# The stage between two transformer layers dissolved: FFN and second-attention queries placed inside the attention rounds

## The chip, the cores and the metric

The kernel runs on one core of a Trainium2 chip. The metric is device microseconds (us) of the whole kernel; lower is better. The engines are TensorE (PE, with its weight loads PEld), VectorE (DVE), ScalarE (ACT), GpSimd (POOL) and SyncE (SP, which only issues transfers here). Each engine takes its instructions in the order in which they are written and waits at semaphores.

## The reference

```python
# x: 4 batches x 512 tokens x 128; ctx: 4 x 77 x 128; 16 heads of 8
x = x + attention0(layernorm(x), ctx, tau, delta)   # softmax((q.k * tau + delta) / sqrt(8)) v, then Wo
x = x + V2(U2(gelu(V1(U1(layernorm(x))) + b1))) + b2   # low-rank FFN, rank 32, 512 hidden
x = x + attention1(layernorm(x), ctx, tau, delta)   # other weights, same context
x = x + moe(layernorm(x))   # 8 experts 128 -> 512 -> 128, the best 2 of each token
```

All is fp32. Every batch depends on itself alone up to the routing of the experts: FFN of batch b needs attention 0 of batch b, attention 1 of batch b needs its FFN.

## The kernel before

The unit of work is a **round** r, the attention of one batch in one layer: r = 0 to 3 are the batches of layer 0, r = 4 to 7 those of layer 1. A round has 8 **steps** p of two heads each. A list `SCHEDULE` of named items sets the order; PE, ACT and DVE each walk through the whole list and do their own part of every item, so an item's place in it is its place in three queues. POOL and SP have orders of their own, written out by hand.

The items of attention, in the order in which one batch needs them:

- `stats`, `apply` n: layer norm number n (0 to 3 for layer 0, 4 to 7 for the FFN of batch n - 4, 8 to 11 for layer 1, 12 to 15 for the experts). DVE makes the statistics, POOL the reciprocal root (`norm`), then DVE (if n is in `ON_VECTOR`) or ACT writes `xn`. `biased` on POOL prepares `xb`, x plus a bias, for the residual.
- `tr`, `xt`: PE transposes `xn`, ACT drains it. `q`, `qh`, `ql`: the query product, its high part (ACT) and its low part (DVE). SP then spreads them over the partitions of `qs` by transfers (`spread_q`).
- `a`: 16 products per round for the maxima of scores, each reduced by DVE into `maxima`. `mt`, `mx`: PE transposes the maxima, ACT drains them, SP puts them into `qs` (`spread_max`). The first `scores` of a round waits for that transfer.
- `scores`, `exp`: two heads a step, PE into one of three `sc` banks, ACT into `probs`. `values` c: four heads times v into the bank `nd`, emptied by ACT in `evac`.
- `nt`, `norm` (r, half), `bt`, `ot`, `o`, `resid`: transposes, normalisation on DVE, transpose, drain on ACT, output product, residual on DVE.
- `k`, `kh`, `kl`, `v`: keys of a layer, values of a batch.

The FFN of a batch is `ftr` (transpose), `fp` (first product, ACT drain to `pstack`, DVE subtracts for the low part), `hidden` (four products, four gelus on ACT), `fq` (back to rank 32, DVE copy), `fo` (output product, DVE adds to x). Small results share two rings of two banks: `ring`, and `mring` for the names in `ON_MAX_RING`. Bank after bank is given out in the order of `SCHEDULE`, and a product waits until the bank two uses back is drained.

`SCHEDULE` is a prologue `BEFORE_0`, the four rounds of layer 0, the list `BETWEEN`, the four rounds of layer 1, and `LATE`. Inside the rounds of a layer the maxima of round r + 1 and the query of round r + 2 are done beside round r (`mt` of r + 1 in step 5). `BETWEEN` holds the FFNs of all batches but their first two steps, the norms of layer 1, the queries of rounds 4 and 5, all maxima of round 4. The routing of batches 0 and 1 to experts (`ROUTE_AT`: tile, transpose, logits, exp, choose, count, place, then POOL scatters rows) lies in rounds 6 and 7, that of 2 and 3 in `LATE`. Then come 40 blocks of expert products in 5 turns of 8.

In `hidden` the four products use the three `sc` banks and `nd`, which no round uses at that time.

## Time and profile before

| | us |
|---|---|
| median of 3 runs (lowest to highest) | 380.85 (380.74 to 384.52) |
| profiled execution, its own time | 383.63 |
| its span | 381.7 |
| PE busy | 296.6 (78%) |
| DVE busy | 199.1 (52%) |
| ACT busy | 187.6 (49%) |
| POOL busy | 134.9 (35%) |

Prologue to the first exp 31.9 us, rounds 0 to 3 to 99.9, the stage between to 165.2, rounds 4 to 7 to 231.9, routing tail to 277.5, experts and end to 381.7. Busy times are averages over these stages; each has its own limit. The mean granted clock of PE over the span is 0.889 of 2.4 GHz.

### The profile page before, as it was taken

The page shows a single profiled execution, that of the slowest core. Times are in us where ns is not written, and L with a number is a line of the kernel's source. Part 1 is how long each engine was busy: PE and PEld are TensorE (multiplying, and loading weights), DVE is VectorE, ACT ScalarE, POOL GpSimd, SP SyncE. Part 2 cuts the span into 40 slices and gives each one's busy share as a digit, 9 for nine tenths or more (in the row PEclk, how much of TensorE's full clock was granted, in tenths as well). Part 3 has the DMA queues.
Part 4 walks back from the last instruction along what each step waited for, and adds up shares of the span by engine and source line. Part 5 has one row for each costly group of instructions (what it writes and reads, how often), then busy time and mean ns, then how long its engine had stood idle before and what let it go on. Part 6 is the DMA issues. An engine that isn't in the chain of part 4 may idle for free.

```text
span 381.7 us, 6642 instructions
## 1 busy us (share of the span) xinstructions
PE 296.6 (78%) x1678; PEld 192.4 (50%) x1679; DVE 199.1 (52%) x677; ACT 187.6 (49%) x446; POOL 134.9 (35%) x181
## 2 busy tenths in 40 slices
PE   7877788988757768488888985845959999999930
PEld 3444244533324335253444442533459998899920
DVE  7676454846425355354646376457324455555515
ACT  7114676676473150237666873320016676677730
POOL 5662520214205010504001117767603544545540
PEclk9999999999997785559999998675969999999985
DMA  7422110139000210102100001101321222222117
GB/s 245 139 83 86 51 58 31 51 99 445 37 0 2 86 45 10 36 1 88 61 29 1 5 3 59 39 33 62 117 56 52 63 75 66 73 66 67 44 54 310
DMA packets 17847, 27.95 MB, mean 73 GB/s; under 512 B 3809, under 2 KB 11018, under 8 KB 17546
## 3 DMA queue, kind: packets, MB, share of 16 engines
q1 hardware_dynamic: 14906, 21.82, 16.7%
q0 software_dynamic: 2352, 5.14, 3.9%
q10 hardware_dynamic: 560, 0.65, 0.6%
q8 instruction: 12, 0.20, 0.2%
q14 instruction: 17, 0.14, 0.1%
HBM read 13.77 MB, written 7.21 MB: 55 GB/s over the span
## 4 chain that ended last, share of the span: by engine, by line
PE 56%; DVE 17%; POOL 8%; issue 7%; ACT 7%; DMA 3%; SPq 0%; DVEq 0%; ACTq 0%; POOLq 0%
PE mring L1201 10%; PE sc L1209 10%; PE nd L1153 6%; PE sc L1140 6%; PE mring L1129 6%; DVE maxima L890 5%; POOL sorted_rows L600 4%; PE ring L1118 3%; PE ring L1248 2%; DVE xn L850 2%; PE sc L1227 2%; PE ring L1162 2%; ACT probs L702 2%; DVE ln_stats L838 2%; PE ring L1194 1%
## 5 line engine op out<-in xcount | busy, mean ns | idle before, releaser
L702 ACT ACTIVATE probs<-sc 77x512 f32<-77x512 f32 x128 | 68.5, 590 | 37.0 <-PE sc L1140 36.7
L890 DVE TENSOR_REDUCE maxima<-mring 128x4 f32<-128x308 f32 x128 | 56.3, 474 | 44.9 <-PE mring L1129 42.3
L804 ACT ACTIVATE probs<-mring,e_b 128x128 f32<-128x128 f32 x160 | 45.8, 368 | 49.8 <-PE mring L1201 49.7
L688 POOL DMA_INDIRECT results<-probs,goes_to x40 | 39.9, 998 | 53.7 <-ACT probs L794 53.1
L1129 PE MATMUL mring<-ka,qs 128*128 128x308 f32 x128 | 44.9, 407 | 12.0 <-DVE maxima L890 10.5
L606 POOL TENSOR_SCALAR ln_var<-ln_mv 128x4 f32<-128x4 f32 x16 | 3.9, 241 | 141.1 <-DVE ln_mv L841 140.8
L1140 PE MATMUL sc<-qs,ka 128*77 128x512 f32 x128 | 48.7, 456 | 3.6 <-ACT probs L702 3.6
L1209 PE MATMUL sc<-w,probs 128*128 x320 | 44.7, 284 | 0.7 <-ACT probs L804 0.7
L1201 PE MATMUL mring<-xs,hid 128*128 128x128 f32 x320 | 44.5, 284 | 0.4 <-DVE hid L1059 0.4
L1129 PEld LDWEIGHTS mring<-ka,qs 128*128 128x128 f32 x128 | 26.3, 211 | 36.1 <-DVE maxima L890 22.2
L1201 PEld LDWEIGHTS mring<-xs,hid 128*128 128x128 f32 x320 | 40.5, 199 | 1.3 <-DVE hid L1059 0.7
L1209 PEld LDWEIGHTS sc<-w,probs 128*128 128x128 f32 x320 | 39.5, 194 | 1.5 <-issue 1.1
L600 POOL DMA_INDIRECT sorted_rows<-hid,slots x32 | 31.4, 980 | 21.1 <-DVE slots L1015 12.5
L1153 PE MATMUL nd<-probs,vm 128*32 128x512 f32 x256 | 35.0, 618 | 3.3 <-ACT nds L728 1.6
L1054 DVE COPY xs<-ring 128x128 f32<-128x128 f32 x40 | 11.6, 291 | 44.1 <-PE ring L1194 44.0
L1227 PE MATMUL sc<-zeros 128*128 128x512 f32 x58 | 30.7, 675 | 1.4 <-DVE zeros L1079 1.4
L1140 PEld LDWEIGHTS sc<-qs,ka 128*77 128x77 f32 x128 | 17.4, 151 | 21.6 <-ACT probs L702 16.9
L1059 DVE COPY hid<-w 128x512 f32 x40 | 17.4, 435 | 4.4 <-PE mring L1201 2.2
L1227 PEld LDWEIGHTS sc<-zeros 128*128 128x128 f32 x58 | 12.1, 220 | 14.3 <-issue 13.1
L1118 PE MATMUL ring<-ident,xn 128*128 128x128 f32 x48 | 8.0, 292 | 13.1 <-DVE xn L850 6.7
L794 ACT ACTIVATE probs<-probs,hid 128x128 f32<-128x128 f32 x40 | 16.6, 415 | 1.6 <-DVE probs L1065 1.5
L1194 PE MATMUL ring<-ident,hid 128*128 128x128 f32 x40 | 11.5, 287 | 5.4 <-DMA hid<-sorted_rows 3.5
(140 smaller groups left out, 404.3 us busy)
## 6 DMA issues: line engine op xcount, KB each, us to landing
qs<-qh SPq DMA_DIRECT2D x16, 256.0 KB, 2.4
w<-in_w SPq DMA_DIRECT2D x2, 2048.0 KB
hid<-sorted_rows SPq DMA_DIRECT2D x40, 72.0 KB, 1.8
qs<-ql SPq DMA_DIRECT2D x8, 256.0 KB, 2.4
...
results<-probs,goes_to POOLq DMA_INDIRECT x40, 2.3
```

The lines of the kernel that those rows point to most:

```text
L600: pool.indirect_dma_start(out=sorted_rows, out_offset=bass.IndirectOffsetOnAxis(ap=to, axis=0), in_=xm[:, b % 2, t], in_offset=None).then_ ...
L688: pool.indirect_dma_start(out=results, out_offset=bass.IndirectOffsetOnAxis(ap=goes_to[:, u:u + 1], axis=0), in_=ys[:, u], in_offset=None) ...
L702: nc.scalar.activation(probs[0:CTX, g % PROB_SLOTS], sc[0:CTX, g % SC_BANKS], ACT.Exp).then_inc(exp_done, 1)
L804: ins = nc.scalar.activation(ht[:, u % 2, i], mring[:, u % 2, 128 * i:128 * i + 128], ACT.Relu, bias=e_b1[:, bass.ds(e[u] * FF_BLOCKS + i, ...
L890: drains(nc.vector.tensor_reduce(maxima[:, r % 2, t, c::GROUPS], src, AX.X, ALU.max), "a", r, i)
L1118: ins = nc.tensor.transpose(bank(*u)[:, 128 * t:128 * t + 128], src[:, t], ident[:])
L1129: fills(nc.tensor.matmul(bank("a", r, i)[:, 0:PER_GROUP * CTX], qs[:, r % Q_SLOTS, c, 128 * t:128 * t + 128], ka[:, r % KA_SLOTS, c], star ...
L1140: nc.tensor.matmul(sc[0:CTX, g % SC_BANKS], ka[:, r % KA_SLOTS, c, CTX * j:CTX * j + CTX], qs[:, r % Q_SLOTS, c], start=True, stop=True).t ...
L1153: ins = nc.tensor.matmul(nd[32 * j:32 * j + 32], vm[:, b, c, j], probs[:, (HEADS * r + PER_GROUP * c + j) % PROB_SLOTS], start=(c % 2 == 0 ...
L1201: ins = nc.tensor.matmul(mring[:, u % 2, 128 * i:128 * i + 128], w1_own[:, u % 2, 128 * i:128 * i + 128], xs[:, u % 2], start=True, stop=True)
L1209: ins = nc.tensor.matmul(sc[:, u % 2, 0:DIM], ht[:, u % 2, i], w2[:, bass.ds(e * FF + i * DIM, DIM)], start=(i == 0), stop=(i == FF_BLOCKS ...
L1227: nc.tensor.matmul(sc[:, 0], zeros[:, 0:128], zeros[:], start=True, stop=True)
```

## The change

`BETWEEN` is gone. Round r = 2 to 5 now carries the FFN of batch r - 2, one item per step (`ftr` in step 0, `fp` 1, `hidden` 2, `fq` 3, `fo` 4). Round r = 3 to 6 carries the norm output, query and maxima of round r + 1 (`tr` in step 0, `q` 1, `ql` 2, maxima in steps 3 to 6, `mt` in step 7). Norm statistics stand in steps 5 and 6, `apply` in step 7. The four hidden products go through `ring` and `mring` alternately (`hr`, `hm`), `fq` and `fo` through `ring`. After each `hidden` ACT loads the table of exp again. The norms 10 and 11 go from ACT to DVE. Keys of layer 1 are made in round 1. SP's order follows, with the small expert tensors loaded in the prologue and the two large weights in quarters. POOL does, per batch, keys, two norms, two bias additions. The routing of batch 0 begins in round 5 and that of batch 1 is a step or two earlier.

```diff
-ON_MAX_RING = ("a", "mt", "fq", "fo")
+ON_MAX_RING = ("a", "mt", "hm")
+A_LATER = {3: range(0, 4), 4: range(4, 8), 5: range(8, 12), 6: range(12, 16)}
-ON_VECTOR = (0, 1, 2, 4, 5, 6, 7, 8, 9)
+ON_VECTOR = (0, 1, 2, 4, 5, 6, 7, 8, 9, 10, 11)
-NORM_ORDER = [*range(7), 8, 7, *range(9, 4 * BATCH)]
+NORM_ORDER = [0, 1, 2, 3, 4, 8, 5, 9, 6, 10, 7, *range(11, 4 * BATCH)]
...
-BETWEEN = [("values", 3, 3), ("evac", 3, 1), ("fp", 2), ("hidden", 0), ("nt", 3, 1), ("norm", 3, 1), ("bt", 3), ("fq", 0), ("hidden", 1),
...
 def round_step(r, p):
+    f, first = r - 2, r == 0
+    ffn, attends = 0 <= f < BATCH, BATCH - 1 <= r < ROUNDS - 1
+    ahead = r + 2 < BATCH
     items = [("scores", r, 2 * p), ("scores", r, 2 * p + 1), ("exp", r, 2 * p), ("exp", r, 2 * p + 1)]
+    if r + 1 < BATCH and p in A_NEXT:
         items += tiles_of(r + 1, A_NEXT[p])
+    if attends and p in A_LATER:
+        items += tiles_of(r + 1, A_LATER[p])
+    if p == 0:
+        items += [("ftr", f)] if ffn else []
+        items += [("tr", r + 1), ("xt", r + 1)] if attends else []
+        items += [("q", r + 2)] if ahead else []
+    elif p == 1:
+        items += [] if first else [("values", r - 1, 3), ("evac", r - 1, 1)]
+        items += [("fp", f)] if ffn else []
+        items += [("q", r + 1), ("qh", r + 1)] if attends else []
+        items += [("qh", r + 2)] if ahead else []
+    elif p == 2:
+        items += [("ql", r + 1)] if attends else []
+        items += [("ql", r + 2)] if ahead else []
+        items += [("hidden", f)] if ffn else []
+    elif p == 3:
         items += [("values", r, 0)]
+        items += [] if first else [("nt", r - 1, 1), ("norm", r - 1, 1)]
+        items += [("fq", f)] if ffn else []
+    elif p == 4:
+        items += [] if first else [("bt", r - 1), ("ot", r - 1)]
+        items += [("fo", f)] if ffn else []
+    elif p == 5:
+        items += [("mt", r + 1), ("mx", r + 1)] if r + 1 < BATCH else []
         items += [("values", r, 1)]
+        items += [] if first else [("o", r - 1), ("resid", r - 1)]
+        items += [("stats", 2 * BATCH + f)] if ffn else []
+    elif p == 6:
         items += [("evac", r, 0)]
-    if p == 7:
+        items += [("stats", BATCH + r - 1)] if 0 < r <= BATCH else []
+    elif p == 7:
+        items += [("mt", r + 1), ("mx", r + 1)] if attends else []
         items += [("values", r, 2)]
-    if p in A_AFTER_NEXT and after:
+        items += [("apply", 2 * BATCH + f)] if ffn else []
+        items += [("nt", r, 0), ("norm", r, 0)]
+        items += [("apply", BATCH + r - 1)] if 0 < r <= BATCH else []
+    if p in A_AFTER_NEXT and ahead:
         items += tiles_of(r + 2, A_AFTER_NEXT[p])
-    if p == 7 and not following:
-        items += [("nt", r, 0), ("norm", r, 0)]
...
-SCHEDULE = BEFORE_0 + layer_rounds(0) + BETWEEN + layer_rounds(1) + LATE
+SCHEDULE = BEFORE_0 + [item for r in range(ROUNDS) for p in range(STEPS) for item in round_step(r, p)] + LATE
...
+        def h_use(b, i):
+            return "hr" if i % 2 == 0 else "hm", b, i
...
             spread_k(1)
+            load_experts(2)
             spread_max(3)
-            sp.dma_start(offset[:, 0], io["regions"]).then_inc(moe_in, 16)
+            load_experts(2)
+            spread_q(4)
+            spread_max(4)
             sp.dma_start(sorted_rows[EXPERTS * REGION:, :], io["pad_rows"][EXPERTS * 128:]).then_inc(pads_sent, 16)
-            spread_q(4)
             spread_q(5)
-            spread_max(4)
+            spread_max(5)
+            load_experts(2)
             spread_q(6)
+            spread_max(6)
+            load_experts(2)
             spread_q(7)
             spread_max(7)
...
+            for b in range(BATCH):
+                keys_for(BATCH + b)
+                norm(2 * BATCH + b)
+                if b + 1 < BATCH:
+                    norm(BATCH + b + 1)
+                biased(2 * BATCH + b)
+                if b + 1 < BATCH:
+                    biased(BATCH + b + 1)
...
                     b, = which
                     for i in range(FF_BLOCKS):
-                        act.wait_ge(h_ready, FF_BLOCKS * b + i + 1)
+                        wait_full(act, *h_use(b, i))
...
+                        drains(nc.scalar.activation(hid[:, b % 2, i], bank(*h_use(b, i)), ACT.Gelu_apprx_tanh,
+                                                    bias=b1[:, i:i + 1]), *h_use(b, i))
+                    stage("exp table")
...
-                if r == BATCH and h == 0:
-                    pe.wait_ge(h_done, FF_BLOCKS * BATCH)
...
-                        nc.tensor.matmul(hbank(i), v1s[0:96, 128 * i:128 * i + 128], pstack[0:96, b % 3],
-                                         start=True, stop=True).then_inc(h_ready, 1)
+                        wait_bank(pe, *h_use(b, i))
+                        fills(nc.tensor.matmul(bank(*h_use(b, i)), v1s[0:96, 128 * i:128 * i + 128], pstack[0:96, b % 3],
+                                               start=True, stop=True), *h_use(b, i))
```

PE at the start of round 4, before. The first row is the last transposes of `BETWEEN`; L1129 is a maxima product (of round 5), L1140 a score, L1248 a query, L1153 the values.

```order
L1118 MATMUL ring<-ident,xn 128x128 x4
L1289 MATMUL ring<-wv,ctx_t 77x128
L1129 MATMUL mring<-ka,qs 128x308 x6
L1140 MATMUL sc<-qs,ka 77x512 x2
L1129 MATMUL mring<-ka,qs 128x308 x3
L1248 MATMUL ring<-xt,wq 128x512
L1140 MATMUL sc<-qs,ka 77x512 x2
L1129 MATMUL mring<-ka,qs 128x308 x2
L1140 MATMUL sc<-qs,ka 77x512 x2
L1129 MATMUL mring<-ka,qs 128x308
L1140 MATMUL sc<-qs,ka 77x512 x2
```

The same place now, behind round 4's first two scores. L1106 are the transposes of `ftr` and `tr`, L1286 is `fp`, L1234 `q`, L1294 `hidden`, L1117 a maxima product, L1126 a score.

```order
L1106 MATMUL ring<-ident,xn 128x128 x8
L1126 MATMUL sc<-qs,ka 77x512 x2
L1139 MATMUL nd<-probs,vm 32x512 x4
L1286 MATMUL ring<-xt,u 128x512
L1234 MATMUL ring<-xt,wq 128x512
L1126 MATMUL sc<-qs,ka 77x512 x2
L1294 MATMUL ring<-pstack,v1s 128x512
L1294 MATMUL mring<-pstack,v1s 128x512
L1294 MATMUL ring<-pstack,v1s 128x512
L1294 MATMUL mring<-pstack,v1s 128x512
L1126 MATMUL sc<-qs,ka 77x512 x2
L1117 MATMUL mring<-ka,qs 128x308 x4
```

The FFN's and the query's first products now stand among the scores, and the maxima, which were the next round's from the start, come behind the hidden products.

ACT at the start of round 4, before: L702 is an exp, L708 `qh`, L741 an `apply`.

```order
L702 ACTIVATE probs<-sc 77x512 x4
L708 ACTIVATE qh<-ring,bqs 128x512
L702 ACTIVATE probs<-sc 77x512 x4
L741 ACTIVATE xn<-x,ln_shift,ln_rstd 128x128
L702 ACTIVATE probs<-sc 77x512 x2
L741 ACTIVATE xn<-x,ln_shift,ln_rstd 128x128 x2
L702 ACTIVATE probs<-sc 77x512 x2
```

And now, from step 1 on, behind the drains of `ftr` and `tr`: L689 is an exp, L715 `evac`, L747 the drain of `fp`, L695 `qh`, L754 the gelus, L737 the load of exp's table.

```order
L715 ACTIVATE nds<-nd 128x512
L747 ACTIVATE pstack<-ring 96x512
L695 ACTIVATE qh<-ring,bqs 128x512
L689 ACTIVATE probs<-sc 77x512 x2
L754 ACT_TABLE_LOAD
L754 ACTIVATE hid<-ring,small 128x512
L754 ACTIVATE hid<-mring,small 128x512
L754 ACTIVATE hid<-ring,small 128x512
L754 ACTIVATE hid<-mring,small 128x512
L737 ACT_TABLE_LOAD
L737 ACTIVATE nothing<-minus_half 1x1
L689 ACTIVATE probs<-sc 77x512 x4
```

Between exps 5 and 6 stand two table loads and four gelus.

DVE in the last steps of round 3, now: L878 is a maxima reduction, L859 the residual, L826 and L829 statistics, L921 `v`, L838 an apply, L847 and L850 the normalisation.

```order
L878 TENSOR_REDUCE maxima<-mring 128x4 x4
L859 TENSOR_TENSOR x<-ring,xb 128x512
L826 BN_STATS ln_stats<-x 128x6 x4
L829 BN_AGGR ln_mv<-ln_stats 128x2 x4
L878 TENSOR_REDUCE maxima<-mring 128x4 x4
L826 BN_STATS ln_stats<-x 128x6 x4
L829 BN_AGGR ln_mv<-ln_stats 128x2 x4
L921 TENSOR_TENSOR vm<-ring,wide 77x2x4x8 x2
L838 TENSOR_SCALAR xn<-x,ln_mv,ln_rstd 128x128 x4
L847 RECIPROCAL rden<-ring 128x32
L850 TENSOR_TENSOR otok<-ring,rden 128x16x16
L838 TENSOR_SCALAR xn<-x,ln_mv,ln_rstd 128x128 x4
```

Two sets of statistics and two applies stand around the last four reductions of the round. Before, the same two norms stood in `BETWEEN`, with no reductions between them:

```order
L871 TENSOR_TENSOR x<-ring,xb 128x512
L951 TENSOR_TENSOR x<-mring,xb 128x512
L838 BN_STATS ln_stats<-x 128x6 x4
L841 BN_AGGR ln_mv<-ln_stats 128x2 x4
L838 BN_STATS ln_stats<-x 128x6 x4
L841 BN_AGGR ln_mv<-ln_stats 128x2 x4
L946 COPY q<-mring 128x512
L850 TENSOR_SCALAR xn<-x,ln_mv,ln_rstd 128x128 x4
```

## Rows read from the trace of the kernel before

**Rows 1.** Windows by stage: PE, PEld, DVE, ACT, POOL busy (x), PEclk, DMA, GB/s.

```profile
49.79:67.34 17.55, 15.54 (x91) 8.22 (x90) 9.39 (x22) 11.48 (x22) 0.45 (x1) 1.00 0.13 47
67.34:84.58 17.24, 15.42 (x94) 8.27 (x92) 10.98 (x32) 11.93 (x23) 4.62 (x7) 1.00 0.19 54
84.58:99.90 15.32, 12.46 (x78) 5.81 (x76) 9.47 (x33) 10.59 (x22) 4.97 (x9) 1.00 0.81 332
99.90:165.24 65.34, 43.04 (x170) 23.36 (x167) 28.70 (x89) 21.33 (x36) 14.74 (x23) 0.73 0.08 26
165.24:183.12 17.88, 15.37 (x67) 7.49 (x67) 8.67 (x26) 11.10 (x24) 4.98 (x10) 0.85 0.14 48
183.12:200.65 17.53, 15.50 (x91) 8.23 (x90) 9.39 (x22) 11.48 (x22) 0.00 (x0) 1.00 0.13 48
200.65:217.17 16.52, 14.38 (x87) 7.13 (x85) 8.88 (x32) 12.33 (x25) 2.26 (x6) 1.00 0.01 2
217.17:231.94 14.77, 13.21 (x90) 7.29 (x90) 8.70 (x39) 11.96 (x27) 4.89 (x7) 1.00 0.05 17
231.94:277.50 45.56, 29.38 (x100) 16.67 (x96) 23.97 (x110) 6.14 (x15) 31.33 (x37) 0.74 0.18 60
```

**Rows 2.** Chain of waits, between the layers: start us, us, what.

```profile
105.41 0.59 ACT pstack L760
106.02 1.28 ACT L767
107.32 2.43 ACT hid L767 x4
...
117.67 0.87 DVE ln_stats L838 x4
...
120.97 0.86 DVE xn L850 x3
```

**Rows 3.** Timeline of SP, rounds 0 and 1: start us, us, issue.

```profile
30.57 0.61 SPq L478 DMA_DIRECT2D qs<-zeros  x1
36.00 1.24 SPq L481 DMA_DIRECT2D qs<-qh  x2
```

**Rows 4.** Timeline of PE, a piece of round 1: start us, us, what.

```profile
53.22 1.06 PE L1153 MATMUL nd<-probs,vm 128*32 128x512 f32 x8
54.22 0.69 PE L1140 MATMUL sc<-qs,ka 128*77 128x512 f32 x2
54.74 0.30 PE L1129 MATMUL mring<-ka,qs 128*128 128x308 f32 x1
54.89 0.60 PE L1263 MATMUL ring<-ident,nds 128*128 128x128 f32 x4
```

**Rows 5.** Costliest groups: busy us, mean ns, idle time before.

```profile
L890 DVE TENSOR_REDUCE maxima<-mring 128x4 f32<-128x308 f32 x128 | 56.3, 474 | 44.9 <-PE mring L1129 42.3
```

**Rows 6.** Chain of waits in the prologue, first query to first maxima.

```profile
9.71 1.11 PE ring L1248 x2
...
12.78 3.07 DMA qs<-ql
...
16.10 0.39 PE mring L1129
```

**Rows 7.** Chain of waits at the first load of routed rows.

```profile
277.49 1.81 DMA hid<-sorted_rows
```

**Rows 8.** Timeline of DVE, round 3, an apply.

```profile
88.49 2.93 DVE L850 TENSOR_SCALAR xn<-x,ln_mv,ln_rstd 128x128 f32<-128x128 f32 x4
```

**Rows 9.** Timeline of POOL, the same stretch.

```profile
90.08 1.26 POOL L634 TENSOR_TENSOR xb<-x,wide 128x512 f32<-128x512 f32 x1
```

**Rows 10.** Timeline of PE, end of round 7.

```profile
236.71 0.64 PE L1187 MATMUL ring<-chosen,before 128*128 128x32 f32 x2 [4.04 <-DVE chosen L995]
...
237.70 1.94 PE L1153 MATMUL nd<-probs,vm 128*32 128x512 f32 x8
```

**Rows 11.** Timeline of POOL, the last scatters.

```profile
265.36 1.00 POOL L600 DMA_INDIRECT sorted_rows<-hid,slots  x1 [0.53 <-DVE slots L1015]
```

More of the change, by code:

```diff
@@ L46 @@
-ON_VECTOR = (0, 1, 2, 4, 5, 6, 7, 8, 9)
+          (1, 0): [("xt", 3)], (1, 2): [("k", 1), ("kh", 1)], (1, 3): [("kl", 1), ("ffn weights",)],
+          (2, 6): [("v", 1, 0)], (3, 6): [("v", 1, 1)], (4, 6): [("v", 1, 2)], (5, 6): [("v", 1, 3)]}
+ROUTE_AT = {(5, 6): [("stats", 0)], (5, 7): [("tile 0", 0)], (6, 0): [("tile 1", 0)], (6, 1): [("tile 2", 0)],
+            (6, 2): [("tile 3", 0)], (6, 3): [("transpose", 0)], (6, 4): [("logits", 0)], (6, 5): [("exp", 0), ("choose", 0)],
+            (6, 6): [("stats", 1), ("count", 0)], (6, 7): [("tile 0", 1), ("place", 0)],
+            (7, 0): [("tile 1", 1)], (7, 1): [("tile 2", 1)], (7, 2): [("tile 3", 1)], (7, 3): [("transpose", 1)],
+            (7, 4): [("logits", 1)], (7, 5): [("exp", 1), ("choose", 1)], (7, 6): [("stats", 2), ("count", 1)]}
@@ L395, in drains @@
             ins.then_inc(drained[i], 1)
-        def hbank(i):
-            return sc[:, i] if i < SC_BANKS else nd[:]
         def ln_of_round(r):
@@ L428, in reader_of @@
         def reader_of(n):
-            return None if n < 2 else ("tr", n - 2) if n < 6 else ("ftr", n - 6) if n < 10 else ("tr", n - 6)
+            before = [i for i in NORM_ORDER[:nth(n) - 1] if i % 2 == n % 2]
+            return None if not before else ("ftr", before[-1] - BATCH) if before[-1] // BATCH == 1 else \
+                ("tr", before[-1] if before[-1] < BATCH else before[-1] - BATCH)
         def ln_slot(n):
```

108 lines of the change are left out of this document (20 added, 88 removed).

## The prediction

> **What bounds the kernel now.** I read the busy time by stage first, because one average hides four stages. In [rows 1] the first line is round 1, the others rounds 2 and 3, the stage between the layers, rounds 4 to 7 and the routing tail. Rounds 1, 2, 4, 5 take 17.2 to 17.9 us and PE is busy 15.4 to 15.5 of them, so there PE is nearly the bound. The stage between takes 65.34 us and no engine fills it: PE 43.0 (of which much at a granted clock of 0.73), DVE 28.7, ACT 21.3. The chain of waits in that stage [rows 2] shows why: layer norm statistics start at 117.67 and the normalised rows only at 120.97, then transpose, query product, and so on, each engine waiting for the one before it. That is the time which the change wants: 65.3 us of hand-overs. What it costs is what the rounds grow by.
>
> **The terms that don't change.** The expert turns from 277.5 us to the end are untouched. The prologue is too, except that SP now issues eight small expert loads before the third query is spread. In [rows 3] SP ends an issue at 31.2 and the next is at 36.0: it waits there for the query, so up to 4.8 us of issues are hidden; cost 0. The large weights go in quarters between query spreads; each pair is issued just after a maximum has been spread and some 5 us before the next spread is wanted; I take 0, and 1 us for the range.
>
> **The pieces of a round.** [Rows 4] give PE's spacing at full clock, start to start: a values group 1.00, a pair of scores 0.52, a maxima product 0.15, four transposes 0.35. A maxima reduction takes DVE 0.474 [rows 5], and as `mring` has two banks, a run of maxima goes at DVE's pace. A query needs 6.39 us from its product at 9.71 to the first maxima product at 16.10, 3.07 of it the last spread's landing [rows 6].
>
> By busy time alone rounds 3 to 5 would be: PE 15.5 of round 1 plus the FFN's about 4.7 = 20.2; DVE 9.4 plus two statistics, two applies (the norms of batches 2 and 3 for layer 1 move from ACT to DVE as well), three FFN drains and a value = 16.4; ACT 11.5 plus two drains of 0.59 [rows 2], four gelus 2.4, two table loads 2.6 and the small exp 0.2 = 17.9. Were nothing to wait, 20 us per round. It will wait, and I follow round 4 from its first score at 0:
>
> 1. Scores, `ftr`, `tr`, scores, values, `fp` bring the query product `q` to 3.4 (0.5 + 0.7 + 0.5 + 1.0 + 0.6, and gaps). By the 6.39 the first maxima product of the next round starts at 9.8. In the old rounds the query was spread a whole round earlier; here its landing is waited for, about 2 us idle, since PE has only the FFN products and scores 6 and 7 to do in between.
> 2. ACT does six exps, then a table load, four gelus and a table load: 1.28 + 2.43 [rows 2] + 1.28 + 0.2 = 5.2 us, from 6.3 to 11.5. Gelu products 1 and 3 stand in `mring`; the second maxima product needs the bank of the fourth gelu, free at 10.0. So maxima 0 to 3, values and `fq` follow until 13.5. Exp 6 comes at 11.5, in time for score 9: ACT's block is just covered.
> 3. From 13.5 to 26.7 PE has 9.4 us of work (four score pairs 2.1, twelve maxima 1.8, two values 2.0, `bt`, `fo`, `o`, `mt`, `nt`, `v` 3.5), but DVE has 12 reductions, `fq`, `fo`, the residual and statistics, some 9.5 us, and PE waits for it: the residual and one set of statistics (0.87 + 0.4) stand ahead of the last four reductions. 13.2 us.
> 4. The edge. The transpose of the maxima, `mt`, is now in the last step (24.8), the next round's first score needs it: `mt` 0.6, its drain 0.6, and a transfer. Bounds for this transfer are 1.81 (a small one, [rows 7]) and 3.07 [rows 6]; I take 2.2, as it is small: 28.4, for 27.8 to 29.1. PE has 1.9 us of values and `nt` against 3.6.
> 5. The other edge. DVE has statistics for the FFN norm at 24.7, then apply for layer 1, normalise, apply for the FFN at 28.0; the next `ftr` stands behind only two scores. GpSimd starts two bias additions of 1.26 at 27.2. [Rows 8 and 9] show that pair: four `xn` took 2.93 beside casts and such an addition, where three took 0.86 alone [rows 2], 1.15 for four, so 1.8 more. `ftr` then starts at 30 to 31 instead of 29.1.
>
> So a full round comes to about 30.5 us. Round 3 starts from the same late `ftr` (round 2's own FFN norm), round 5 has no FFN norm behind it: 29. Round 2 has the FFN and the table loads, no query chain; by the same walk its last score is at 19.5, but the norm of the next FFN batch ends at about 25: 25 us. Round 6 has no FFN but the maxima of round 7, and its `choose` (some 3.5 us of DVE; PE waits 4.04 for one in [rows 10]) stands ahead of the last four reductions: 30.5. Rounds 0 and 1 get a norm and the layer 1 keys earlier: +1.
>
> The rule on the port: the Trainium skill, SBUF — State Buffer, "Who interferes with whom", says that a VectorE instruction in a two-port mode and a GpSimd instruction exclude each other for a whole instruction. By that two additions back to back could hold `xn` for 2.5 us, and by the rows 1.8.
>
> **The tail.** Before, PE waits 4.04 us for the choice of batch 1 at the end of round 7 and does the last values at 237.70 [rows 10]. Round 7's first exp is at 217.17 [rows 1], so its first score is at about 216.7 and the last values 21.0 behind it. Now that choice is one step earlier, with two scores and a values group behind it, and the same walk gives 17.7 instead of 21.0. The last scatters start at 265.36 [rows 11], behind the residual of round 7 and then norm, choice, count and place of batch 3, which all follow the last values. The scatters of batch 1 ahead of them on POOL move by 2 us only and may hold the norm; I take 3 us gained, for 2 to 5.
>
> **The sum**, against the span of 381.7: rounds 0 and 1 +1; round 2 +8 (25 - 17.2); round 3 +15 (30.5 - 15.3); round 4 +12.6; round 5 +11.5; round 6 +14; tail -3; stage between -65.3. Together -6, a span near 376. The profiled execution took 383.63 with a span of 381.7, and the median of the runs is 380.85: the difference is laid on the median, so **375 us**. The uncertainty is that of five rounds walked: 2 us each in the same direction is 10 us. Within 1% is about what a measurement of this kernel can't tell from no change.
>
> **Rivals.**
> First, the rounds overlap better than the walk says. PE's queue might find the edges covered (transfer in 1.8, no port conflict) and the maxima come tighter: 26 us for rounds 3 to 5, 26 for round 6, 22 for round 2: 13 + 4.5 + 3 = 20 us less, 355. For it speaks that no engine has more than 20.2 us of work; against it that both edges are in-order waits on a chain, which no other queue can shorten.
> Second, slower: PE's clock. In the stage between the granted clock is 0.73, in round 4 0.85, in the other rounds 1.00 [rows 1]. In the old rounds at full clock PE is busy 81% or more; in mine it is so two thirds of the time, with three waits of some 2 us each. If the clock is at 1.2 GHz for the first half of rounds 3 to 6, their 9 us of products take 18 there; most of it lies in idle time, but values, `fp`, `q` lie on the query chain (2.4 us more) and the rest about 1: 3.5 x 4 = 14 more than the forecast, 389. It decides over the forecast from some 1.5 us per round on. Round 4 before speaks against its full price: it began at half clock and took 17.88 against 17.53 of round 5.
> Third, table loads. The profile has gelu starting 0.02 us after a load, 1.30 us after the drain before it [rows 2], so six more loads are 7.7 us of ACT, already in step 2. A price in which every switch also empties ACT's pipeline would put off exp 6 in four rounds; if each switch cost twice as much, 2.6 x 4 = 10 more, 385. The Trainium skill, ScalarE: Activation LUTs, "What ACT_TABLE_LOAD costs", has 1283 ns for the load, which the rows bear out, and 1380 ns of drain, which they don't show.
> Fourth, the change does not do what it says: the order printed for PE shows the FFN and query products inside rounds 2 to 6 and none between, so this is excluded; a gain of 0 can come only from waits.
>
> **Chances.** Forecast 0.45 (366 to 383), better overlap 0.20 (355), clock 0.22 (389), table loads 0.05 (385), something else 0.08, split evenly. Faster by over 1% (below 377): 0.30 of the forecast, 0.20, 0.03, so 0.53; within 1%: 0.15 of the forecast, 0.01 of the table loads and 0.03: 0.19; slower: the clock, the rest of the table loads and 0.02: 0.28. The range reaches into both sides: 357 to 390.
>
> **What would show it.** Rounds 3 to 5 of 29 to 32 us between their first exps; PE idle before the first score of rounds 4 to 7 for 1.5 to 2.5 us, released by the transfer of the maxima; PE idle before the first maxima product, released by the query's last spread; `xn` of DVE near 0.7 each in the last step of rounds 2 to 4; a table load of 1.28 eight times in four rounds; the granted clock in rounds 3 to 6, above 0.85 if I am right, below 0.7 if the second rival is. Wrong would be the forecast if PE's busy time in a round came to over 85% of it.

## The result, and the profile after

The changed kernel takes **409.25 us** (median of 4 runs, 407.95 to 411.74) against 382.0 us of the kernel before in the same comparison: a ratio of 1.0712, with a 95% interval of 1.0631 to 1.0794. It is 27 us slower, where the prediction said 6 us faster and 390 at most. The profiled span is 407.5 us, 25.8 more than before. The ratios here and below leave out runs in a slower state of the chip, while the medians hold all runs, so a ratio is not exactly the quotient of two medians.

The busy time by stage of the changed kernel, rounds 1 to 7 and the tail, cut from one round's first exp to the next one's; it answers to [rows 1]. The columns are PE, PEld, DVE, ACT, POOL busy (x), the granted clock, DMA share, GB/s.

```profile
50.73:74.37 23.64, 16.69 (x93) 8.76 (x92) 14.30 (x38) 12.00 (x23) 4.22 (x7) 0.97 0.29 100
74.37:100.07 25.70, 22.03 (x111) 11.31 (x110) 10.53 (x36) 16.56 (x30) 1.68 (x4) 0.83 0.13 43
100.07:139.33 39.26, 27.81 (x123) 13.32 (x122) 20.91 (x58) 18.06 (x31) 9.86 (x14) 0.83 0.10 34
139.33:174.28 34.95, 26.20 (x123) 13.11 (x122) 18.66 (x53) 18.06 (x32) 7.64 (x13) 0.85 0.11 36
174.28:211.21 36.93, 27.87 (x123) 13.57 (x123) 16.78 (x50) 18.55 (x32) 6.87 (x13) 0.82 0.15 53
211.21:244.19 32.98, 24.23 (x111) 13.26 (x110) 14.02 (x44) 13.72 (x29) 1.70 (x4) 0.79 0.14 50
244.19:261.04 16.85, 12.19 (x79) 5.66 (x77) 7.94 (x36) 11.47 (x24) 8.48 (x10) 0.98 0.10 35
261.04:303.30 42.26, 27.44 (x96) 14.83 (x92) 20.67 (x96) 5.92 (x14) 26.27 (x31) 0.76 0.17 56
```

The stage between is gone as forecast, 65.3 us. Against it, round by round over [rows 1]: rounds 0 and 1 grew by 7.0 us (0.9 and 6.1), round 2 by 8.5, rounds 3 to 6 by 23.9, 17.1, 19.4 and 16.5, and round 7 with the tail gave 1.2 back. The sum is +25.8. The clock column is the second thing to see: no round from 2 to 6 has more than 0.85, where before rounds 1 to 3 had 1.00. PE is busy 26 to 28 us in rounds 3 to 5, not 20: its instructions have become longer.

The edge between rounds 3 and 4, from the timeline of all engines (start us, us, what, the idle time before and what ended it):

```profile
136.29 1.12 DVE L838 TENSOR_SCALAR xn<-x,ln_mv,ln_rstd 128x128 f32<-128x128 f32 x4
...
138.16 2.49 POOL L631 TENSOR_TENSOR xb<-x,wide 128x512 f32<-128x512 f32 x2
138.22 3.40 DVE L838 TENSOR_SCALAR xn<-x,ln_mv,ln_rstd 128x128 f32<-128x128 f32 x4
...
138.84 0.69 PE L1126 MATMUL sc<-qs,ka 128*77 128x512 f32 x2 [1.51 <-DMA qs<-mx]
...
141.67 1.97 PE L1106 MATMUL ring<-ident,xn 128*128 128x128 f32 x8 [2.14 <-DVE xn L838]
```

The first score waits 1.51 us for the maxima's transfer, as forecast. Behind it PE waits 2.14 more for `xn`: DVE's four instructions take 3.40 us beside GpSimd's two additions; the four at 136.29, ahead of these, took 1.12. The eight transposes then take 1.97 us; at full clock they take 1.09 (below).

The middle of round 3, from the timeline of all engines:

```profile
113.83 0.60 SPq L468 DMA_DIRECT2D qs<-ql  x1
...
116.50 0.19 PEld L1117 LDWEIGHTS mring<-ka,qs 128*128 128x128 f32 x1 [2.42 <-DMA qs<-qh]
...
116.53 0.38 PE L1117 MATMUL mring<-ka,qs 128*128 128x308 f32 x1 [1.96 <-ACT hid L754]
...
117.23 1.28 ACT L737 ACT_TABLE_LOAD   x1
...
117.27 0.91 PE L1117 MATMUL mring<-ka,qs 128*128 128x308 f32 x2 [0.36 <-ACT hid L754]
...
119.02 1.93 PE L1139 MATMUL nd<-probs,vm 128*32 128x512 f32 x8
...
121.93 1.94 PE L1302 MATMUL ring<-hid,u 128*32 128x512 f32 x8
...
124.35 1.07 ACT L689 ACTIVATE probs<-sc 77x512 f32<-77x512 f32 x2 [4.66 <-PE sc L1126]
```

PE waits 1.96 us with the first maxima product. The product's row names a gelu, but the gelu whose bank it takes, the second, had ended at 116.06. The row of its weights names the query's spread: the last transfer of it was issued at 113.83, 2.70 us before the product, and kernels 2, 8 and 9 below have the same 2.70 or 2.71 us between the two. So this is the wait for the query. The bank of the fourth gelu holds only the next product, for 0.36 us. What follows, values, `nt` and `fq`, all stands ahead of the next scores and runs at 1.2 GHz: 1.93, 1.11 and 1.94 us instead of 1.06 [rows 4 has the values], 0.66 and 1.07. ACT loads its second table until 118.5, does two exps and is then idle 4.66 us for a score. The load itself is 1.28 us, as [rows 2] had it.

Round 6, the choice of batch 0 on DVE ahead of the last four maxima, on PE:

```profile
237.32 1.01 PE L1117 MATMUL mring<-ka,qs 128*128 128x308 f32 x2 [3.82 <-DVE maxima L878]
```

Round 1, DVE, its middle and end:

```profile
60.06 0.53 DVE L892 SCALAR_TENSOR_TENSOR kl<-ring,small,kh 128x308 fp32r<-128x308 f32 x1
...
65.72 0.69 DVE L859 TENSOR_TENSOR x<-ring,xb 128x512 f32<-128x512 f32 x1 [2.85 <-PE ring L1148]
...
71.24 1.60 DVE L838 TENSOR_SCALAR xn<-x,ln_mv,ln_rstd 128x128 f32<-128x128 f32 x4
```

DVE takes keys and weights first, waits 2.85 us for the output product and does statistics and the normalised block, all ahead of maxima on which PE waits (1.09, 1.66 and 2.53 us there). One reduction takes 0.474 us as in [rows 5].

The end of round 7, answering to [rows 10] and [rows 11] (PE, then GpSimd's last scatter):

```profile
259.02 0.41 PE L1173 MATMUL ring<-chosen,before 128*128 128x32 f32 x2 [3.47 <-DVE chosen L983]
...
262.65 1.66 PE L1139 MATMUL nd<-probs,vm 128*32 128x512 f32 x8
```

```profile
290.74 1.01 POOL L597 DMA_INDIRECT sorted_rows<-hid,slots  x1 [2.28 <-DVE slots L1003]
```

The last values start 19.0 us behind round 7's first score (at 243.69), for 21.0 before, and the last scatter 28.1 us behind the values, for 27.7 before.

### The profile page after: what moved, and what is told of

It is laid out like the page before. It is cut to its first block, busy times and chain, and to the rows that moved or that the text cites. A ratio compares the mean times of both kernels' runs of the same rounds, so it can differ in the third digit from the quotient of the medians.

```text
span 407.5 us, 6649 instructions
## 1 busy us (share of the span) xinstructions
PE 306.1 (75%) x1678; PEld 193.5 (47%) x1679; DVE 205.0 (50%) x685; ACT 193.4 (47%) x447; POOL 134.2 (33%) x177
## 4 chain that ended last, share of the span: by engine, by line
PE 53%; DVE 19%; issue 7%; ACT 7%; POOL 6%; DMA 5%; SPq 0%; DVEq 0%; ACTq 0%; POOLq 0%
PE mring L1187 9%; PE sc L1195 9%; PE nd L1139 7%; PE mring L1117 6%; DVE maxima L878 5%; PE sc L1126 4%; DVE xn L838 4%; POOL sorted_rows L597 4%; PE ring L1106 3%; ACT probs L689 2%; PE ring L1249 2%; DVE ln_stats L826 2%; PE ring L1148 2%; ACT hid L754 2%; PE ring L1302 1%
## 5 line engine op out<-in xcount | busy, mean ns | idle before, releaser
L689 ACT ACTIVATE probs<-sc 77x512 f32<-77x512 f32 x128 | 68.6, 588 | 74.6 <-PE sc L1126 74.6
L878 DVE TENSOR_REDUCE maxima<-mring 128x4 f32<-128x308 f32 x128 | 56.0, 474 | 39.7 <-PE mring L1117 36.8
L1117 PE MATMUL mring<-ka,qs 128*128 128x308 f32 x128 | 44.4, 401 | 35.2 <-DVE maxima L878 23.2
L1126 PE MATMUL sc<-qs,ka 128*77 128x512 f32 x128 | 50.8, 475 | 8.0 <-DMA qs<-mx 4.6
L1117 PEld LDWEIGHTS mring<-ka,qs 128*128 128x128 f32 x128 | 26.3, 209 | 56.6 <-DVE maxima L878 35.9
L1139 PE MATMUL nd<-probs,vm 128*32 128x512 f32 x256 | 42.7, 747 | 1.2 <-ACT nds L715 1.2
L597 POOL DMA_INDIRECT sorted_rows<-hid,slots x32 | 31.3, 978 | 19.8 <-DVE slots L1003 11.3
L1213 PE MATMUL sc<-zeros 128*128 128x512 f32 x58 | 29.5, 654 | 1.4 <-DVE zeros L1067 1.4
L1126 PEld LDWEIGHTS sc<-qs,ka 128*77 128x77 f32 x128 | 18.1, 160 | 24.4 <-ACT probs L689 9.4
L847 DVE RECIPROCAL rden<-ring 128x32 f32<-128x32 f32 x16 | 5.7, 357 | 28.0 <-PE ring L1249 28.0
L838 DVE TENSOR_SCALAR xn<-x,ln_mv,ln_rstd 128x128 f32<-128x128 f32 x44 | 18.5, 481 | 1.0 <-POOL ln_rstd L611 0.9
L1249 PEld LDWEIGHTS ring<-ident,nds 128*128 128x128 f32 x64 | 8.8, 174 | 20.2 <-issue 18.0
```

What stands on the lines that cost most here:

```text
L597: pool.indirect_dma_start(out=sorted_rows, out_offset=bass.IndirectOffsetOnAxis(ap=to, axis=0), in_=xm[:, b % 2, t], in_offset=None).then_ ...
L689: nc.scalar.activation(probs[0:CTX, g % PROB_SLOTS], sc[0:CTX, g % SC_BANKS], ACT.Exp).then_inc(exp_done, 1)
L838: ins = nc.vector.tensor_scalar(xn[:, s, t], x[:, b, t], ln_mv[:, s, t, 0:1], ln_rstd[:, s, t:t + 1], ALU.subtract, ALU.mult)
L878: drains(nc.vector.tensor_reduce(maxima[:, r % 2, t, c::GROUPS], src, AX.X, ALU.max), "a", r, i)
L1117: fills(nc.tensor.matmul(bank("a", r, i)[:, 0:PER_GROUP * CTX], qs[:, r % Q_SLOTS, c, 128 * t:128 * t + 128], ka[:, r % KA_SLOTS, c], star ...
L1126: nc.tensor.matmul(sc[0:CTX, g % SC_BANKS], ka[:, r % KA_SLOTS, c, CTX * j:CTX * j + CTX], qs[:, r % Q_SLOTS, c], start=True, stop=True).t ...
```

## The experiments

The question: the rounds cost 32 us more than the walk of the prediction. Theory A: TensorE at half clock behind short waits. Theory B: the waits themselves, set by the order on VectorE, GpSimd and ScalarE. Rival C: the table loads. All ratios are to the kernel before on the same chip. Round pitches are those of one profiled execution each; in rounds 0 to 2, where most of these kernels have the same code, they differ by up to about 2 us from profile to profile, and round 5 by 3 us between kernels 9 and 18.

| kernel | us | ratio (95%) | rounds 3, 4, 5, 6 |
|---|---|---|---|
| changed kernel | 409.25 | 1.0712 (1.0631 to 1.0794) | 39.3 34.9 36.9 33.0 |
| 1 added products | 396.79 | 1.0348 (1.0256 to 1.044) | 35.6 33.3 31.5 32.5 |
| 2 no table loads | 403.37 | 1.053 (1.0438 to 1.0622) | 38.4 34.8 34.5 32.9 |
| 3 maxima earlier | 413.63 | 1.0815 (1.0711 to 1.0918) | 37.9 37.4 40.0 33.3 |
| 4 biases later | 398.10 | 1.0407 (1.0299 to 1.0515) | 36.2 31.3 32.9 33.0 |
| 5 = 1 + 4 | 392.02 | 1.0272 (1.0223 to 1.0322) | 32.2 29.4 33.1 31.5 |
| 6 keys in round 2 | 408.00 | 1.0666 (1.0622 to 1.071) | 38.0 37.1 35.1 33.0 |
| 7 routing as before | 405.73 | 1.061 (1.0568 to 1.0653) | 39.3 35.0 36.9 27.6 |
| 8 values first | 399.16 | 1.0422 (1.0371 to 1.0474) | 35.2 31.8 32.8 34.0 |
| 9 = 4 + 7 + 8 | 380.29 | 0.9917 (0.9879 to 0.9954) | 32.9 28.7 28.6 22.7 |
| 10 = 9 + edge product | 379.15 | 0.9912 (0.9878 to 0.9946) | 32.8 28.5 28.9 22.7 |
| 11 = 9 + all of 1 | 379.64 | 0.99 (0.9866 to 0.9934) | 31.9 29.7 30.4 22.7 |
| 12 = 11, statistics later | 379.27 | 0.9899 (0.9859 to 0.994) | not used |
| 13 = 4 + 8 | 385.96 | 1.008 (1.0043 to 1.0118) | 33.0 28.4 30.0 28.9 |
| 14 = 4 + 7 | 390.82 | 1.0181 (1.0087 to 1.0276) | 34.6 31.2 31.2 26.6 |
| 15 = 9, no table loads | 377.33 | 0.9831 (0.9759 to 0.9903) | 31.6 27.4 30.3 22.8 |
| 16 = 7 + 8 | 392.32 | 1.0248 (1.0172 to 1.0324) | 34.0 32.8 32.0 22.7 |
| 17 = 6, residual later | 405.45 | 1.0587 (1.0531 to 1.0643) | 37.8 37.6 34.4 32.9 |
| 18 = 9 + 17 | 376.76 | 0.9754 (0.9693 to 0.9815) | 30.6 29.3 31.6 22.7 |

**1, the clock.** Products of zeros where PE waits.

```diff
+    items = ([("fill sc", r)] if p == 0 and r >= BATCH else []) + items
...
+        items += [("fill nd", r)] if ffn or attends else []
...
+                elif kind == "fill nd":
+                    pe.wait_ge(nd_copied, 2 * which[0])
+                    for _ in range(2):
+                        nc.tensor.matmul(nd[:], zeros[:, 0:128], zeros[:], start=True, stop=True)
```

> The changed kernel with products of zeros added where TensorE waits: one (two instructions of 0.59 us) ahead of the first score of rounds 4 to 7, into the bank that this score writes next, and two (2.4 us) behind the hidden products of rounds 2 to 6, into the bank of the values, which is empty there. The output is the same. Theory A (the clock): what the rounds cost over the forecast is TensorE at half clock behind the short waits, with values 1.94 instead of 1.06 us, fq 1.94, fp 1.58 and the transposes 1.97 on the path; the added products keep it at full clock, 4 to 5 us a round come back in rounds 3 to 6, and the time falls from 409 to 390 to 397. Theory B (the order of the waits on VectorE and ScalarE sets the pitch, TensorE catches up at either clock): the time stays within 1% or gets worse by what the products take (up to 2 us a round, 409 to 417), though the granted clock rises.

Measured 396.8, 12.5 us less, as theory A has it. Added work, nothing taken away. Round 3 of this kernel by its window:

```profile
100.40:136.00 35.60, 26.72 (x129) 13.09 (x128) 20.95 (x58) 18.09 (x32) 9.89 (x14) 0.95 0.11 38
```

and PE in rounds 3 and 4:

```profile
117.94 1.07 PE L1141 MATMUL nd<-probs,vm 128*32 128x512 f32 x8
...
119.52 1.07 PE L1312 MATMUL ring<-hid,u 128*32 128x512 f32 x8
...
138.33 1.09 PE L1108 MATMUL ring<-ident,xn 128*128 128x128 f32 x8 [2.14 <-DVE xn L840]
...
139.98 1.94 PE L1141 MATMUL nd<-probs,vm 128*32 128x512 f32 x8
```

With the middle filled, values and `fq` are back at 1.07 us and the clock at 0.95. The 2.14 us for `xn` at the edge stay, and the clock falls behind them one group later: transposes 1.09 and values 1.94, where the changed kernel has 1.97 and 1.06. So the clock is a cost of its own, and not all of it.

**2, the table loads.** `ACT.Gelu_apprx_tanh` becomes `ACT.Identity`, and `stage("exp table")` behind it goes, so this kernel leaves the gelu out.

> The changed kernel with Identity in place of Gelu in the hidden layer, and without the load of the exponential's table behind it: it leaves the function out, and so both table loads of each FFN (8 loads of 1.28 us in rounds 2 to 5). If ScalarE's block of step 2 stands on the path as a whole, 2.6 us in each of four rounds come back, and perhaps twice that where the clock stays up for it: 399 down to 393. If the block is covered (TensorE's maxima and VectorE set the pitch), less than 1 us a round: 406 to 409. Rounds 6 and 7 stay as they are in either case.

5.9 us, between the two expectations; 10.2 us of loads went. Rival C is real but small. The largest part, 3.1 us, comes in round 2 (25.7 to 22.6): with no new query to wait for, its maxima products waited 1.15 and 0.75 us for gelus in the changed kernel. Round 3 gives 0.9 us and round 4 0.1. Its middle in round 3, SP and PE:

```profile
110.42 0.60 SPq L468 DMA_DIRECT2D qs<-ql  x1
...
113.13 0.72 PE L1116 MATMUL mring<-ka,qs 128*128 128x308 f32 x2 [1.97 <-DMA qs<-qh]
```

The gelus are over at 111.67 + 0.70 = 112.37, and the first maxima product still waits 1.97 us, as long as with the loads, now with the query's transfer as the only name. Values and `fq` behind it take 1.93 and 1.94 us here too. The slow stretch in the middle thus needs no table load.

**3 and 4, the edge from two sides.**

```diff
-A_LATER = {3: range(0, 4), 4: range(4, 8), 5: range(8, 12), 6: range(12, 16)}
+A_LATER = {3: range(0, 5), 4: range(5, 11), 5: range(11, 16)}
```

(with `mt`, `mx` from step 7 to 6), and in the other kernel, on GpSimd:

```diff
+                wait_xn(pool, BATCH + b + 1 if b + 1 < BATCH else 2 * BATCH + b)
                 biased(2 * BATCH + b)
```

> The changed kernel with the next round's sixteen score products and maxima in steps 3 to 5 instead of 3 to 6, and the transposed maxima and their transfer in step 6 instead of at the end of step 7 (rounds 3 to 6). The wait of 1.5 us ahead of the first score of rounds 4 to 7 goes. If the edge and the fall of the clock behind it are what costs (theory A), 1.5 us of wait and 2 to 3 us of slow instructions behind it go in each of four rounds: 390 to 399. If VectorE's order sets the pitch (theory B), the maxima are only more crowded: within 1% of 409.

4.4 us slower: beyond both expectations. PE at the edge between rounds 3 and 4:

```profile
141.66 1.97 PE L1106 MATMUL ring<-ident,xn 128*128 128x128 f32 x8 [3.81 <-DVE xn L838]
```

The first score, at 137.17, no longer waits for the transfer, but PE then waits 3.81 us for `xn` in one piece, and the transposes start 4.5 us behind that score, not 2.8. Values and `fp` take 1.94 and 1.80 us behind it, for 1.06 and 1.13. Round 4's second half is shorter (13.3 us from the score at 161.28 to the next round's first, for 15.0), its first half longer (24.1 us for 19.9). So the crowded maxima are not the main cost here. With the transfer off the edge, the late `xn` is what is left.

> The changed kernel with GpSimd waiting for the last normalised block of the round before it makes its two additions of the biases (2.48 us for two), so that they don't run beside VectorE's four tensor_scalar. These then take 1.15 us instead of 2.93 to 3.40. On the path of the transposes for the next queries: 1.8 to 2.2 us in each of rounds 2 to 4 and 1.8 in round 5: 400 to 404. If the normalised block is not on the path (the clock or the maxima are), within 1% of 409.

11.1 us less, more than was expected for `xn` alone. The edge between rounds 3 and 4, all engines:

```profile
135.10 1.11 DVE L839 TENSOR_SCALAR xn<-x,ln_mv,ln_rstd 128x128 f32<-128x128 f32 x4
...
135.71 0.69 PE L1127 MATMUL sc<-qs,ka 128*77 128x512 f32 x2 [1.51 <-DMA qs<-mx]
...
136.26 1.09 PE L1107 MATMUL ring<-ident,xn 128*128 128x128 f32 x8
136.29 2.51 POOL L631 TENSOR_TENSOR xb<-x,wide 128x512 f32<-128x512 f32 x2 [1.23 <-DVE xn L839]
...
137.75 1.06 PE L1140 MATMUL nd<-probs,vm 128*32 128x512 f32 x8
```

`xn` takes 1.11 us, and GpSimd's additions take 2.51 as before, out of its way. The wait for the transfer, 1.51, is the same as ever, and the clock does not fall for it alone: the transposes take 1.09. The values start 2.04 us behind the first score, not 5.58 (138.84 to 144.42 in the changed kernel). The port thus cost 2.3 us and the slow instructions behind the second wait about 1.2. The Trainium skill, SBUF — State Buffer, "Who interferes with whom", has the shared port as an exclusive lock; by that the two additions, 2.5 us, would be added whole to 1.11, an estimate of 3.6 us, and the trace, 3.40, is near it.

**5, do they share a cost?** Both edits of 1 and 4.

> Both the added products and the later biases. Alone the products gave 12.5 us (409.25 to 396.8), the biases 11.1 (to 398.1). If the two repair different costs (TensorE's clock in the middle of a round, VectorE's slow normalised block at the edge), the sum holds: 384 to 388. If the later biases had won their 3 to 4 us a round largely because TensorE, waiting less, kept its clock there, the two overlap: 390 to 396.

392.0: the second expectation. Together they give 17.2 us, for a sum of 23.6. Part of what either gives is the same, and the expectation named the clock for it.

**8, the middle by order alone.** The four maxima of step 3 stand behind values and `nt`.

```diff
-    if attends and p in A_LATER:
+    if attends and p in A_LATER and p != 3:
...
         items += [] if first else [("nt", r - 1, 1), ("norm", r - 1, 1)]
+        items += tiles_of(r + 1, A_LATER[p]) if attends else []
```

> The changed kernel with the first four maxima of the next round (step 3 of rounds 3 to 6) behind the first products of the values and the transposes of the numerators instead of ahead of them: TensorE has 2 to 3 us of ready work in the 2 us that the bank of a hidden block makes it wait. Theory A: the wait and the slow clock behind it go in part, 1.5 to 2.5 us in each of three or four rounds: 400 to 404. Theory B (VectorE's maxima set the pitch from there, and now begin later): 409 to 413.

10.1 us less for an order, a little more than theory A had. PE and ACT in round 3:

```profile
116.31 1.06 PE L1140 MATMUL nd<-probs,vm 128*32 128x512 f32 x8
...
118.37 0.38 PE L1118 MATMUL mring<-ka,qs 128*128 128x308 f32 x1 [0.27 <-issue]
...
120.43 1.07 PE L1303 MATMUL ring<-hid,u 128*32 128x512 f32 x8
...
121.92 1.08 ACT L690 ACTIVATE probs<-sc 77x512 f32<-77x512 f32 x2 [0.40 <-PE sc L1127]
```

The wait for the query is filled with 1.7 us of ready work, and 0.27 us of it is left: the last transfer is issued at 115.66 and the product starts at 118.37. `fq` is at full clock, and the score for ACT comes 2.9 us behind the fourth gelu's end at 119.06, not 7.1 (117.22 to 124.35).

**7 and 6, two smaller places.** The routing table of before; and `k`, `kh`, `kl` and the FFN's weights in steps 0 and 1 of round 2, `apply` 4 last in round 1.

> The changed kernel with the routing of batches 0 and 1 at the steps where it stood before the change (one batch's choice in step 1 of round 7 and not in step 5 of round 6). In round 6 (33.0 us) four score products of the next round wait 3.82 us for VectorE's choice. If that is on the path, round 6 falls to 29 to 30 and round 7 with what follows grows by no more than 1 to 2: 406 to 408. If round 6 is set by the transfers of the queries as the rounds before it, nothing falls and the tail grows: 409 to 413.

> The changed kernel with the keys' projection of the second layer and the three instructions on the FFN's weights in steps 0 and 1 of round 2 (in the changed kernel steps 2 and 3 of round 1), and the normalised block of batch 0 behind the last three maxima of round 1 instead of ahead of them. If these are the 6 us that round 1 grew by (23.6 against 17.5), it falls to 19 to 21 and round 2 grows by 1 to 2: 405 to 407. If it was the residual and the statistics ahead of the maxima, which stay, round 1 stays at 23 and the whole within 1% of 409.

7 takes 5.4 us off round 6 (33.0 to 27.6) and the tail keeps 2 of them: 3.5 in all. 6 takes 3.5 off round 1 (23.6 to 20.1), gives 2.2 to round 2, and ends 1.3 us less, which its interval doesn't tell from nothing: most of the cost has moved to the next round.

**9 to 12, together.**

> The changed kernel with three changes of order and no added work: the biases behind the last normalised block (alone 11.1 us), the first maxima behind the values (alone 10.1 us), the routing at its steps of before (alone 3.5 us). If each repairs a cost of its own the sum holds: 383 to 387. If the first two share one (TensorE's clock in the middle of a round), half of the smaller is lost: 388 to 392. If one of them only counts where the other wait stands, 392 to 397.

380.3: 29.0 us less, past every expectation, where the sum is 24.8. That surplus of 4.2 is made of five medians, each with an interval of some us, and is not clear of noise. No work was added or taken away against the changed kernel; GpSimd only got one more wait. Its rounds 3 to 6:

```profile
100.20:133.10 32.90, 25.70 (x123) 12.38 (x122) 18.27 (x59) 18.20 (x32) 8.74 (x13) 0.90 0.12 41
133.10:161.70 28.60, 22.47 (x123) 11.46 (x123) 16.86 (x54) 17.83 (x31) 7.16 (x12) 1.00 0.13 44
161.70:190.30 28.60, 23.72 (x124) 11.76 (x123) 14.17 (x40) 17.87 (x31) 6.99 (x10) 0.94 0.19 67
190.30:213.10 22.80, 18.20 (x100) 9.23 (x99) 11.92 (x39) 13.54 (x28) 1.70 (x4) 1.00 0.20 74
```

PE runs the same work in rounds 3 to 5 in 71.9 us of busy time, not 81.9, and the three rounds take 90.1, not 111.1. So 10 of the 21 us are slower instructions and the other 11 idle time.

> The three changes of order together, and one added product of zeros (1.2 us) ahead of the first score of rounds 4 to 7, where TensorE waits for the transfer of the maxima. If the clock still falls at this edge (values, transposes and fp at 1.9 us behind it), 1 to 2 us a round come back against the kernel without the product: 3 to 8 us less than it. If the clock holds by then, nothing changes (within 2 us).

> The same with the two added products in the middle of rounds 2 to 6 as well. With the values ahead of the maxima TensorE waits little there, so the 2.4 us of products now cost what they gave before: 0 to 6 us more than with the edge's product alone. If the middle still loses its clock, 3 to 6 us less than with the edge's product alone, and near or below the kernel before (378 to 384).

> The same with both places filled, and the statistics of the FFN's residual (1.2 us on VectorE) behind the last four maxima of step 6 instead of ahead of them (rounds 2 to 5). The wait of 1.53 us of TensorE for VectorE's maxima there goes, and the transfer of the maxima starts about 1.2 us earlier: 3 to 5 us less over four rounds. If GpSimd's power for the normalised block becomes the last at the edge instead, within 2 us of the kernel without it or above.

All three within 1.2 us of kernel 9. Filling PE is worth 12.5 us on the changed kernel and nothing here: what it had paid for was by now ordered away.

**13, 14, 16, the pairs.**

> The changed kernel with the biases later and the first maxima behind the values, the routing where the change put it. If the surplus of 4 us of the three moves together lies between these two (each takes away one of the two waits after which TensorE runs at half clock in a round), rounds 3 to 5 take 33, 28.5 and 28.5 us and round 6 stays at 33: 384 to 388. If they only add: 387 to 389; if they share one cost: 392 or more.

> The changed kernel with the biases later and the routing at its steps of before, the first maxima ahead of the values. The two touch different rounds (3 to 5, and 6), so they should only add: 393 to 396, with round 6 at 27 to 28. Round 6 at 23 would say that the later biases count there too.

> The changed kernel with the first maxima behind the values and the routing at its steps of before, the biases where they were. With the routing in the way the maxima's move made round 6 longer (34.0 against 33.0); with the choice gone it should make it shorter, 22 to 24, if the wait in the middle of round 6 is the same as in rounds 3 to 5: then 389 to 392. If round 6 needs the later biases for it: 27 and 394 to 396.

The pairs give 23.3, 18.4 and 16.9 us, 2.1, 3.8 and 3.3 over their parts, which is within the noise of these medians, so the rounds have to show it. In round 4 biases and values simply add (34.9 becomes 31.3, 31.8 and, with both, 28.4). One surplus does show, in round 6: values first costs 1.0 there while the choice stands in the way, and with the routing moved as well the round takes 22.7, for 33.0, with or without the biases. The row of kernel 16:

```profile
201.50:224.20 22.70, 18.15 (x99) 9.17 (x98) 10.74 (x29) 13.48 (x27) 1.70 (x4) 1.00 0.18 71
```

Clock 1.00, against 0.79. In kernel 13 round 6 takes 28.9, 4 to 5 us less than with either edit alone, at a clock of 0.88, though neither takes the choice away; this is seen but not explained.

**15, the loads again.**

> The three moves together, with Identity in place of Gelu and no table loads (the function is left out). TensorE's clock is at 0.9 to 1.0 there, so what comes back is the time of the eight loads alone: 2.6 us a round as far as they lie on the path. Expected 0.5 to 1.5 us a round, 374 to 378 (380.3 with them); 370 would say that the whole of both loads is on the path, 380 that they are covered.

The gelu is left out here too. 3.0 us less than kernel 9, where leaving the loads out of the changed kernel gave 5.9; the intervals of 9 and 15 overlap, so the difference between the two gains is not shown. Round 2 is 3.1 us shorter in this pair as in the first (25.8 to 22.7). Rounds 3 and 4 give 1.3 and 1.2, and round 5 takes 1.7 more.

**17 and 18, round 1.** On top of kernel 6, in round 1 `o` and `resid` in step 6 and `stats` 4 in step 7.

```diff
-        items += [] if first else [("o", r - 1), ("resid", r - 1)]
+        items += [] if r < 2 else [("o", r - 1), ("resid", r - 1)]
...
+        items += [("evac", r, 0)] + ([("o", r - 1), ("resid", r - 1)] if r == 1 else [])
```

> The changed kernel with the second layer's keys and the FFN's weights in round 2, batch 0's normalised block behind the last maxima of round 1, and also the output product and residual of batch 0 in step 6 and its statistics in step 7 of round 1 (step 5 and 6 in the changed kernel). If VectorE's wait of 3.0 us for the output product, ahead of maxima for which TensorE waits, is the rest of round 1's cost, round 1 falls from 20.1 to 17.5 to 18.5 us and the whole by 1 to 2 us against the kernel without it: 405 to 407. If the normalised block of batch 0 then comes late for round 2, round 2 grows by as much: 408 to 410.

> The three changes of order of the fastest kernel so far (380.3 us) and the one of round 1. If round 1's gain is not handed back in round 2, 377 to 379; if it is, 380 to 382.

17 gives 2.5 us more than 6 with intervals that just overlap: round 1 takes 19.2 for 20.1, which misses the 17.5 to 18.5 expected, and round 2 26.0 for 27.9. DVE in round 1:

```profile
65.47 0.69 DVE L861 TENSOR_TENSOR x<-ring,xb 128x512 f32<-128x512 f32 x1 [3.48 <-PE ring L1150]
...
67.44 0.86 DVE L828 BATCH_NORM_STATS2 ln_stats<-x 128x6 f32<-128x128 f32 x4
```

DVE's wait for the product has not gone (3.48 us); the statistics, though, are behind the maxima now. Kernel 18 takes 376.8 us and is the fastest. By its median it is 1.6% below the kernel before, by its ratio 2.5% (0.9693 to 0.9815), so it is faster, and whether by 2% is open. Against kernel 9 it gains 3.5 us across two comparisons, whose intervals don't overlap.

## Why the prediction was wrong

- **The stage between, -65.3**: right.
- **Rounds 0 and 1, +1**: measured +7.0. The step failed: these items were costed at 1 us without a walk of round 1. DVE's keys, weights, statistics and block stand ahead of maxima, and moving them takes round 1 from 23.6 to 19.2 (6, 17), though only 3.8 us of the whole come back.
- **Round 2, +8**: measured +8.5. Right, although PE is busy 22.03 of its 25.70 us, 86%, and over 85% in a round was to be the sign of a wrong forecast.
- **Steps 1 and 2 of the walk (rounds 3 to 6)**: this failed most. The second half was right: the walk has 14.9 us from the scores at 13.5 to the next round's first, and round 4 took 15.0 (158.78 to 173.78). The first half, 13.5 plus 2.1 for the late `ftr`, 15.6, took 19.9 (138.84 to 158.78). Kernel 9 does it in 13.5 (132.57 to 146.08); the rows of both stand below the list. Every product in the walk had the duration of [rows 4], at full clock. In the changed kernel they ran at 1.2 GHz behind the two waits that the walk itself had found, and there they stand on the path. Of the 4.3 us, 1.3 had come by the first maxima product (13.25 us behind the first score, for 9.8 and 2.1), and 3.0 came between it and the score at 158.78 (6.7 us for 3.7). Round 3 is the furthest off, and already its `xn` is later: PE waits 4.47 us for it, for 2.14 in round 4.
- **The wait for the query's landing**, about 2 us: 1.96 and 1.93 in rounds 3 and 4, right, and 2.60 in round 6. **The bank of the fourth gelu** holds the second maxima product as forecast, for 0.36 and 0.18 us. Step 2 has "values and `fq` follow". That ready values stood behind a blocked product, and what that does, was not priced: 10.1 us (kernel 8).
- **The port, +1.8** a round: measured 2.3 us for `xn`, and 3.1 to 4.0 a round with what follows (kernel 4).
- **The edge**, 1.5 to 2.5 us of idle time from the transfer: 1.51 to 1.53 before rounds 4 to 6, right; before round 7 there is none. **Table loads**: eight of 1.28, gelu 0.02 us behind them; leaving them out gave 5.9 and 3.0 us (2, 15), 3.1 of either in round 2.
- **Round 6, +14**: +16.5; the choice holds PE 3.82 us, and the 3.5 to 4 us forecast for it was right. **The tail, -3**: -1.2; the choice of batch 1 still costs PE 3.47 us, for 4.04.
- **The second rival** had the mechanism, TensorE's clock, and a price near to what filling alone gave back: 14 us for four rounds, and 12.5 (kernel 1). Its 389 is still 20 us short: the rest is the waits themselves, `xn` beside GpSimd and rounds 0, 1 and 6. What spoke against it was wrong. It was to show in a granted clock below 0.7, and the forecast in one above 0.85; it was 0.79 to 0.85, between the two. A mean clock says nothing about where the slow stretches lie: kernel 8 saves 10.1 us at a mean of 0.868 over the span, the changed kernel has 0.874.

PE in round 4 of the changed kernel, its middle and the end, and the same two places' starts in kernel 9:

```profile
158.78 0.69 PE L1126 MATMUL sc<-qs,ka 128*77 128x512 f32 x2
...
173.78 0.70 PE L1126 MATMUL sc<-qs,ka 128*77 128x512 f32 x2 [1.53 <-DMA qs<-mx]
```

```profile
132.57 0.69 PE L1128 MATMUL sc<-qs,ka 128*77 128x512 f32 x2 [0.68 <-DMA qs<-mx]
...
146.08 0.69 PE L1128 MATMUL sc<-qs,ka 128*77 128x512 f32 x2
```

Terms over the forecast, by span: 6.0 (rounds 0, 1), 0.5, 8.9, 4.5, 7.9, 2.5 (rounds 2 to 6), 1.8 (tail): 32.1. Round 3 of kernel 9 takes 4.3 us more than its round 4, and most of that, 3.7, lies ahead of the score behind `fq` (17.2 us for 13.5). `xn` comes later there: PE waits 2.64 us for it at 103.02, for 0.56 in round 4, and the transposes and values behind take 1.44 and 1.93 us, for 1.09 and 1.07. Open is how the rest of the 32.1 us divides between the clock and the waits, and why round 6 is shorter in kernel 13.
